# Reordering a software-pipelined correlation stage: statistics a step earlier, row products a step later, three value projections moved across a barrier

**Trace summary.** One profiled execution on the slowest core, in us unless ns is written; L12 is line 12 of the kernel. 1 busy time (PEld: TensorE's weight loads), 2 busy tenths in 40 slices (PEclk: granted clock), 3 DMA queues, 4 the chain that ended last, 5 costly groups with the idle time before them and its releaser, 6 DMA issues. The chain is left out here.

```text
span 1265.0 us, 24324 instructions
## 1 busy us (share of the span) xinstructions
PE 1094.9 (87%) x5989; PEld 751.6 (59%) x5990; DVE 772.6 (61%) x1895; ACT 446.6 (35%) x884; POOL 747.9 (59%) x970
## 2 busy tenths in 40 slices
PE   5889758999999998589999999998339999999995
PEld 4666545666666665346665666564226777777773
DVE  2887437888888888277888887874232232232321
ACT  1555211222222222245656565545012233332231
POOL 1555236666666666266568887877625656656552
PEclk8999978999999999789999999999559999999997
DMA  5576241110101100326665666562014444343332
GB/s 185 188 223 202 88 110 42 28 30 20 33 17 33 53 13 1 92 64 153 177 155 148 159 173 149 140 167 64 21 22 61 69 65 64 62 63 63 61 61 30
DMA packets 107913, 112.16 MB, mean 89 GB/s; under 512 B 27223, under 2 KB 94808, under 8 KB 107592
## 3 DMA queue, kind: packets, MB, share of 16 engines
q1 hardware_dynamic: 83856, 82.98, 24.7%
q0 software_dynamic: 18752, 19.84, 9.9%
q10 hardware_dynamic: 5248, 8.65, 2.4%
HBM read 74.49 MB, written 36.54 MB: 88 GB/s over the span
## 5 line engine op out<-in xcount | busy, mean ns | idle before, releaser
L1517 DVE TENSOR_REDUCE c_negmax<-c_ps_s 128x2 f32<-128x512 f32 x256 | 164.4, 682 | 51.2 <-PE c_ps_s L1744 50.8
L2068 PE MATMUL e_ps_h<-w,e_xT 128*128 x568 | 182.3, 464 | 1.5 <-ACT e_xT L1966 1.5
L1484 ACT ACTIVATE c_probs<-c_ps_t 128x1024 f32<-128x1024 f32 x128 | 131.1, 1024 | 101.1 <-PE c_ps_t L1756 100.1
L1053 PE MATMUL f_ps_h<-guT,b_qT 128*128 128x352 f32 x512 | 162.3, 471 | 3.8 <-ACT b_qT L903 3.7
L1943 POOL DMA_INDIRECT out_dram<-e_y,e_row x71 | 112.3, 1581 | 67.1 <-DVE e_y L2009 35.1
L2068 PEld LDWEIGHTS e_ps_h<-w,e_xT 128*128 128x128 f32 x568 | 103.2, 192 | 48.7 <-issue 3.9
L1769 PE MATMUL c_ps_o<-c_probs,c_va 128*32 128x256 f32 x1024 | 122.9, 387 | 10.2 <-POOL c_probs L1328 10.0
L1053 PEld LDWEIGHTS f_ps_h<-guT,b_qT 128*128 128x128 f32 x512 | 97.0, 194 | 57.8 <-issue 8.9
L1937 POOL DMA_INDIRECT e_x<-x3n,e_idx x71 | 69.7, 982 | 84.0 <-DVE e_idx L2015 77.1
L1064 PE MATMUL f_ps_d<-dnT,f_hqT 128*128 128x256 f32 (+1 forms) x384 | 97.3, 396 | 19.6 <-DVE x L983 16.6
L1742 PE MATMUL c_ps_s<-c_kst,c_qst 96*128 96x256 bf16 x512 | 97.3, 281 | 15.3 <-DMA r_w<-L_ffn_router_weight_dram 10.9
(11 more groups left out here) (301 smaller groups left out, 2081.7 us busy)
## 6 DMA issues: line engine op xcount, KB each, us to landing
k_parts<-a_kp SPq DMA_DIRECT2D x16, 384.0 KB, 3.6
c_kst<-k_parts SPq DMA_DIRECT2D x32, 192.0 KB
q_parts<-c_qp SPq DMA_DIRECT2D x16, 384.0 KB, 8.2
c_qst<-q_parts SPq DMA_DIRECT2D x32, 192.0 KB
w<-in_L_ffn_w_dram ACTq DMA_DIRECT2D x8, 704.0 KB, 5.2
c_qst<-in_x_dram SPq DMA_DIRECT2D x16, 256.0 KB, 2.8
x<-in_ctx_turned_dram SPq DMA_DIRECT2D x16, 256.0 KB, 3.1
c_qst<-in_ctx_heads_dram SPq DMA_DIRECT2D x16, 256.0 KB, 2.9
```

Source lines behind the costliest of these rows:

```text
L1053: a = nc.tensor.matmul(ps_h[:, q, 0:HALF], qT[:, p, t, c], k.guT[:, c, q * HALF:(q + 1) * HALF], start=(c == 0), stop=(c == CH - 1))
L1484: nc.scalar.activation(probs[:, g % 4], ps_t[:].rearrange("p h (t s) -> p h t s", t=TT), ACT.Exp).then_inc(exp_done, 1)
L1517: nc.vector.tensor_reduce(negmax[:, h], ps_s[:, j].rearrange("p (t s) -> p t s", t=TT), X, ALU.max, negate=True).then_inc(max_done, 1)
L2068: m = nc.tensor.matmul(ps_h[:, p, q, 0:EF], xT[:, p, c], w1[:, bass.ds(off + (c * 2 * EF + q * EF), EF)], start=(c == 0), stop=(c == CH - 1))
```

**Timings so far.**

- time, median of 3 runs: 1267.18 us (1264.74 to 1269.41)
- profiled execution, its own time: 1267.1 us
- its span in the trace: 1265.0 us
- mean granted TensorE clock: 0.947
- TensorE busy: 1094.9 us, 87%
- VectorE busy: 772.6 us, 61%
- ScalarE busy: 446.6 us, 35%
- GpSimd busy: 747.9 us, 59%

**Task.**

```
x = x + autocorrelation_attention(layernorm(x), ctx)      # changed here
x = x + fp4_ffn(layernorm(x))                              # its weights are quantised here
x = x + sliding_window_attention(layernorm(x), ctx)
x = x + mixture_of_experts(layernorm(x))

# autocorrelation_attention, x and ctx are (16, 256, 256)
corr = irfft(rfft(q) * conj(rfft(k)))         # circular correlation of q and k
mean_value = corr.mean(axis=(heads, channels))
index = top_k(mean_value.mean(batch), 5)      # the same 5 lags for all batches
out = sum_i softmax(mean_value[:, index])_i * roll(v, index_i) @ Wo.T + bo

# every row of the FFN weights, blocks of 16
scale = max(abs(w)) / 6;  w = grid_fp4(w / scale) * scale
```

**Modification.** Six things are done. (1) VectorE makes the variance three steps ahead, at the end of a step, and the shift directly behind the evacuation of g. (2) ScalarE takes the square root at the front of its step, and evacuates y a step later. (3) TensorE multiplies g with the context for the step before (`rows_of(n - 1)`), and the sums of skewed rows lie five steps back instead of four; g gets a second buffer. (4) The queue stores y and loads the skewed rows one step later. (5) The share of weights is quantised one pair ahead, the first share in front of step 0, none in the last two steps. (6) The first three of the eight put-off projections, their evacuation and the last projection's stand at the end of `stage_correlate`, not at the front of `stage_lags`. The two loops over steps have one iteration less and two steps more unrolled, on VectorE, ScalarE and GpSimd.

```diff
+EARLY_VALUES = 3
-        g = sb("a_g", [P, CH, S])
+        g = sb("a_g", [P, 2, CH, S])
@@ queue
                     if since(n, 3):
                         store_keys(n - 3, i - 2 + p, 1 - p)
-                        store_out(n - 3, i - 2 + p, 1 - p)
                     if since(n, 4):
-                        skewed(n - 4, i - 2, p)
+                        store_out(n - 4, i - 2, p)
+                    if since(n, 5):
+                        skewed(n - 5, i - 3 + p, 1 - p)
...
-                skewed(B - 4, B // 2 - 2, 0)
-                for n in range(B - 3, B):
-                    store_keys(n, n // 2, n % 2)
-                    store_out(n, n // 2, n % 2)
+                for n in range(B - 5, B):
+                    if n >= B - 3:
+                        store_keys(n, n // 2, n % 2)
+                    if n >= B - 4:
+                        store_out(n, n // 2, n % 2)
                     skewed(n, n // 2, n % 2)
@@ GpSimd
-                with pool.Fori(0, B // 2) as i:
+                settle_weights(0)
+                with pool.Fori(0, B // 2 - 1) as i:
                     for p in range(2):
                         rest(i * 2 + p, p)
                         low(i * 2 + p, p)
-                    settle_weights(i)
+                    settle_weights(i + 1)
+                for n in range(B - 2, B):
+                    rest(n, n % 2)
+                    low(n, n % 2)
@@ ScalarE
                 def step(i, p, n):
+                    if ahead(n, 2):
+                        std_of(n + 2)
                     key_high(n, i, p)
                     if ahead(n, 1):
                         transposed(n + 1, (p + 1) % 2)
                     if ahead(n, 2):
-                        std_of(n + 2)
+                        normed(n + 2, p)
                     key_middle(n, p)
-                    if ahead(n, 2):
-                        normed(n + 2, p)
-                    rows_out(n, i, p)
+                    if since(n, 1):
+                        rows_out(n - 1, i - 1 + p, 1 - p)
@@ VectorE
                 def step(i, p, n):
                     dve.wait_ge(g_done, n + 1)
-                    dve.wait_ge(y_done, n + 1)
+                    dve.wait_ge(y_done, n)
                     for c in range(CH):
-                        m = nc.vector.tensor_scalar(g[:, c], ps_g[:, c], k.kbias[:, c:c + 1], None, ALU.add)
+                        m = nc.vector.tensor_scalar(g[:, p, c], ps_g[:, c], k.kbias[:, c:c + 1], None, ALU.add)
                     m.then_inc(g_out, 1)
                     if ahead(n, 2):
-                        variance(i, p + 2, n + 2)
-                    if p == 0:
-                        scale_weights(i)
-                    else:
-                        stretch_weights()
+                        shift_of(n + 2, p)
                     if ahead(n, 2):
-                        shift_of(n + 2, p)
-                    if p == 1:
-                        dve.wait_ge(v_done, i + 1)
-                        k.projected(n, ps_v[:]).then_inc(v_out, 1)
+                        if p == 0:
+                            scale_weights(i + 1)
+                        else:
+                            stretch_weights()
+                    if p == 0 and since(n, 2):
+                        dve.wait_ge(v_done, i)
+                        k.projected(n - 1, ps_v[:]).then_inc(v_out, 1)
+                    if ahead(n, 3):
+                        variance(i, p + 3, n + 3)
...
+                variance(0, 2, 2)
                 dve.wait_ge(k.ffn_loaded, 16 * 5)
+                scale_weights(0)
+                stretch_weights()
                 steps(dve, step)
+                dve.wait_ge(v_done, B // 2)
+                k.projected(B - 1, ps_v[:]).then_inc(v_out, 1)
+                for m in range(EARLY_VALUES):
+                    dve.wait_ge(v_done, B // 2 + 1 + m)
+                    k.projected(2 * m, (ps_g, ps_x, ps_v)[m][:]).then_inc(v_out, 1)
@@ TensorE
                     m.then_inc(g_done, 1)
-                    if since(n, 4):
-                        k.sum_rows(pe, n - 4, i - 2, p)
                     if ahead(n, 1):
                         transposes(i, p + 1, n + 1)
-
-                    pe.wait_ge(ld_c[p], i * 16 + 16)
...
-                    if p == 1:
-                        after(pe, v_out, i)
-                        k.project(pe, n, ps_v).then_inc(v_done, 1)
+                    if since(n, 1):
+                        rows_of(n - 1)
+                    if since(n, 5):
+                        k.sum_rows(pe, n - 5, (n - 5) // 2, 1 - p)
...
+                rows_of(B - 1)
+                k.sum_rows(pe, B - 5, (B - 5) // 2, 1)
+                for m, ps in enumerate((ps_g, ps_x, ps_v)[:EARLY_VALUES]):
+                    if ps is ps_v:
+                        pe.wait_ge(v_out, B // 2)
+                    k.project(pe, 2 * m, ps).then_inc(v_done, 1)
@@ stage_lags, TensorE and VectorE
-                for m in range(3):
-                    project(m)
...
-                for m in range(3):
-                    projected(m)
```

More of the change, by code:

```diff
@@ L284, in steps @@
                 step(n // 2, n % 2, n)
-            with eng.Fori(0, B // 2 - 3) as i:
+            with eng.Fori(0, B // 2 - 4) as i:
                 for p in range(2):
                     step(i + 2, p, i * 2 + 4 + p)
-            for p in range(2):
-                step(B // 2 - 1, p, B - 2 + p)
+            for n in range(B - 4, B):
+                step(n // 2, n % 2, n)
         ahead = lambda n, d: not isinstance(n, int) or n + d < B
@@ L437, in _ @@
                 steps(act, step)
+                rows_out(B - 1, B // 2 - 1, 1)
             @block.vector
@@ L520, in transposes @@
                     m.then_inc(xT_done, 1)
+                def rows_of(n):
+                    i, p = divmod(n, 2)
+                    pe.wait_ge(ld_c[p], i * 16 + 16)
+                    pe.wait_ge(g_out, n + 2)
+                    pe.wait_ge(y_out, n + 1)
+                    for a in range(TT):
+                        for c in range(CH):
+                            turned = k.xr[:, n * TT + c].rearrange("p (a s) -> p a s", a=TT)
+                            m = nc.tensor.matmul(ps_y[:, 0:S], g[:, p, c, a * P:(a + 1) * P], turned[:, :, ::-1] if a == 0 else turned[:, ::-1, ::-1],
+                                                 start=(a == 0 and c == 0), stop=(a == TT - 1 and c == CH - 1))
+                    m.then_inc(y_done, 1)
+                    if p == 1:
+                        after(pe, v_out, i)
+                        k.project(pe, n, ps_v).then_inc(v_done, 1)
                 def step(i, p, n):
@@ L617, in project @@
                 def project(m):
-                    after(pe, v_out, m - 1)
+                    after(pe, v_out, m - EARLY_VALUES - 1)
                     k.project(pe, 2 * m, ps_v[:, m % 2]).then_inc(v_done, 1)
-                for m in range(3):
-                    project(m)
                 for c in range(CH):
@@ L662, in projected @@
                 def projected(m):
-                    dve.wait_ge(v_done, m + 1)
+                    dve.wait_ge(v_done, m - EARLY_VALUES + 1)
                     k.projected(2 * m, ps_v[:, m % 2]).then_inc(v_out, 1)
-                for m in range(3):
-                    projected(m)
                 dve.wait_ge(pe_done, 1)
```

**Outcome.** Slower: a run takes 1.3% more time than it did.

The changed kernel takes 1284.27 us (median of 4 runs, 1279.65 to 1286.86) against 1267.85 us for the kernel before: ratio 1.0126, 95% interval 1.0095 to 1.0157. It is slower by about 16 us. The execution that was profiled, the shortest of the four, took 1279.65 us, with a span of 1277.9 us and a mean granted TensorE clock of 0.938 (0.947 before).

What follows compares the result with a forecast made beforehand. The prediction took TensorE and VectorE, passing each step back and forth, to bound the six pairs, and TensorE to end the stage. It summed -3.4 + 3.5 - 4.2 = -4.1 us to 1263.0 us, range 1257.0 to 1268.5.

Steps and rivals of the forecast that it cites:

- The end: Score evacuation of step 14 to the lag stage's correction matmul: 17.7 us, 4.2 less; TensorE, not the queue, ends the stage.
- The early values: Three put-off projections, 7.07 us, ahead of the barrier fill TensorE's idle time while the queue's last transfer is issued.
- The weights ahead of step 0: One share of weight work moves before step 0, where 5.8 us are idle; VectorE reaches step 0 some 3.5 us later.
- The steps: Six pairs of correlate steps: 12.7 us a pair instead of 13.27, 3.4 us less in all, from VectorE's score waits.
- The strongest way to the other side: Key-store loop sets the pace: a pair of 13.9 us, 3.8 + 3.5 - 4.2, about 1270 us; slower overall given 0.06.

**Why the prediction was wrong.**

A time of 1263.0 us was forecast (range 1257.0 to 1268.5): 3.4 us less in six pairs of steps, 3.5 us more at the start, 4.2 us less at the end. Measured were 1284.3 us. In the traces the six pairs, from step 2 to step 14, took 0.3 us more, the start, from the stage's first row statistics to step 2, 2.3 us more, and the end, from step 14 to the first matmul of the lag sums, 4.5 us more. So the end missed its forecast by 8.7 us, the steps by 3.7, and the start was 1.2 us better.

**The end: this is the main cause of the slowdown, and the sign was wrong.** The forecast gave 17.7 us from the score evacuation of step 14 to the correction matmul of the lag stage, on the ground that TensorE and no longer the queue would end the stage. It took 26.48 us. This is the step of the forecast that failed: its gain of 4.2 us became a loss of 4.5. Storing y a step later puts one more store and skewed load of y (the load waits until the store has landed) into the queue's last stretch, and they stand in front of the store of the key parts of step 13. That store went out at 131.83 us; ScalarE's key split of step 15 needs its buffer and waited 3.52 us for it; and since y is now evacuated a step late, the y of step 14 stands behind this key split and its middle part on ScalarE. TensorE waited 4.08 us for it with the last row product, then ran that product in 3.75 us and the projection in 3.20 us instead of 1.96 and 1.89, and the three put-off projections, now in front of the barrier, came behind that. With the key stores of steps 13 and 14 moved ahead, and nothing else, the end took 19.92 us and the ratio to the kernel before fell from 1.0126 to 1.0034. The prediction looked at the queue's last transfer only, not at what a transfer in the middle of the queue frees for ScalarE.

A second term was put at nothing. With row products a step later, the row product and the projection of step 13 (1.89 us each) stand behind the scores of step 14 and so lengthen the end: with the key stores moved ahead it took 19.92 us, in the kernel before with the early values alone 16.06. The start has this work less, and with the weights in their steps it took 20.56 us instead of 22.15. This is read from the traces; no run tests it by itself.

**The early values were right.** Three projections in front of the barrier were forecast to fill idle time. In the kernel before this part alone gave a ratio of 0.9963 (0.9940 to 0.9985), and the end shrank from 21.94 to 16.06 us. In the changed kernel the late row product swallowed it: with the projections put back behind the barrier, the correction matmul started at about the same time (151.94 against 151.79 us).

**The weights ahead of step 0: the direction was right, the set-off was not seen through.** The forecast had VectorE 3.5 us later at step 0; it was 1.6 us later there (11.28 us after the first statistics, 9.72 before) and 2.3 us later at step 2. Between the two, the second share of weights waited 1.56 us for GpSimd, which was still at the first, and the score matmul of step 2 ran in 3.68 us at the low clock behind a wait of 4.22 us. Measured against the same kernel with the weights in their steps it cost 3.9 us at step 2 (24.43 against 20.56), and what the last two steps saved by it was not on the path of the end: with the weights in them the end took 25.26 us. Undoing this part alone gave a ratio of 1.0056 to the kernel before, and undoing it together with the late key store 0.9996 (0.9973 to 1.0019). The two costs are 26.48 - 19.92 = 6.6 us and 3.9 us of trace time, and the two undone together came out at 120.08 us from the first statistics to the correction matmul, where the sum gives 130.8 - 10.5 = 120.3. They add up to more than the loss of 7.1 us in this stretch (130.8 against 123.7), because the early values gain 5.9 us and the start without those weights 1.6, while the later row products lose 3.9.

**The steps: one wait was turned into others.** 12.7 us a pair were forecast, on the ground that normalising would no longer wait behind the weight arithmetic; 13.31 were measured, as before (13.27). VectorE does wait less for the scores, 3.4 us instead of 6.5 between 40 and 128 us. But the weights now begin directly behind the shift, and their buffers must first be released by GpSimd: this wait grew from 0.9 to 6.5 us in the same stretch. Before, the last projection's evacuation (0.68 us) and a longer wait for the scores stood there too and covered more of GpSimd's work. And ScalarE's wait moved by one link: for the shift it fell from 26.6 us to 2.3, but the square root now at the front of ScalarE's step waits for a variance that VectorE makes at the end of its own, behind the weights (28.4 us between 28 and 138 us). The transposed rows, and so TensorE's score matmul, stand behind it. The waits of VectorE in the changed kernel, 40 to 128 us:

```profile
DVE a_w_amax L473 <- POOL dn L379: 6.5, 6, 1.7
DVE a_g L498 <- PE a_ps_g L562: 3.4, 5, 1.2
```

These waits fall in front of the score matmul, and there the clock fell too. In the six pairs of the changed kernel three score matmuls ran at granted clocks of 0.51 to 0.55 and took 3.5 to 3.7 us instead of 1.9 to 2.0; in the kernel before none did, and one row product (3.19 us). The first two:

```profile
55.38 3.68 PE L562 MATMUL a_ps_g<-a_xnT,qk 128*128 128x256 f32 x8 [2.18 <-ACT a_xnT L419]
...
82.69 3.68 PE L562 MATMUL a_ps_g<-a_xnT,qk 128*128 128x256 f32 x8 [1.88 <-ACT a_xnT L419]
```

The clock alone doesn't explain the missing gain: with ScalarE's middle key part ahead of the normalising the stretch had a granted clock of 1.00 and still took 78.65 us.

The step of the prediction that failed here is that a wait removed would be time gained; that VectorE's order decides what GpSimd's work hides behind was left out. Which wait sets the pace is not shown: with the middle key part earlier the six pairs took 78.65 us, with the key stores ahead of the key loads in every step 78.18, while the kernel before took 76.70 with that same edit. Against the kernel before with the same edit, no trace shows a gain of the reordering in the steps. Keeping a second set of weight buffers was not tried.

**The strongest way to the other side**, that the loop of the key stores sets the pace, named the right resource and put it in the wrong place: it was to lengthen the pairs to 13.9 us, but the pairs kept their length and the store came late at the end of the stage. One of its grounds was not new: the key split stood ahead of the transposed rows in ScalarE's step before the change as well.

**What is left open.** The trace of the changed kernel has 8.7 us more up to the next stage, 1.7 of them in the lag stage, where a projection ran in 3.46 us instead of 1.99. The times differ by 16 us. From the first matmul of the next stage on no line was changed, yet this rest took 1100.6 us before, 1104.6 after, and between 1096.2 and 1112.8 in the traces of the variants. No cause was found for that, and about half of the 16 us is put down to no part of the change. With the late key store and the early weights both undone, the time fell by all of the 16 us, though the trace up to the next stage got only 10.7 us shorter.

**What to carry to other kernels.**

When a transfer is moved in an in-order queue, look at what stands behind it, above all at stores that free a buffer: their lateness appears on another engine, under the name of the transfer and not of its wait. A step shifted by one needs the loop's tail worked out as carefully as its middle, since there the same waits stand one behind the other with nothing to cover them. When work is made to run a step later, count what it adds behind the last step as well as what it takes from in front of the first. And a wait that disappears from one place is a gain only if it does not come back at the next: here 26.6 us for the shift came back as 28.4 us for the variance, and VectorE's wait for the scores as one for GpSimd, so look for it in the waits of all engines.

**What the hardware showed.**

The late start at the end cost twice. With TensorE's wait of 4.08 us the granted clock fell: it was 1.00 before the wait, 0.92 on average over it and 0.50 behind it (busy time in the changed kernel, with the granted clock behind GpSimd's column):

```profile
130.00:133.00 3.00, 3.00 (x15) 2.53 (x14) 0.88 (x2) 1.07 (x3) 1.34 (x2) 1.00 0.43 133
133.90:138.00 4.10, 0.04 (x1) 0.01 (x1) 0.00 (x0) 1.70 (x4) 1.54 (x2) 0.92 0.57 187
138.00:141.70 3.70, 3.68 (x9) 2.98 (x10) 0.00 (x0) 0.00 (x0) 0.77 (x1) 0.50 0.25 78
```

At 0.50, the lower of the two levels (1.2 GHz), the row product took 3.75 us; at full clock it took 1.96 in the kernel with the key stores ahead. The Trainium skill, TensorE: Matmul & The Clock Gate, section Part 1: The HAM clock gate, says that the idle engine falls back to 1.2 GHz and that there is no level between this and 2.4 GHz; the row of 0.50 agrees with the first, and 0.92 is a mean over a stretch in which the clock changed. A wait did not always lower the clock: behind one of 2.23 us at 67.4 us the score matmul ran in 1.99 us, behind one of 2.18 us at 53.2 us in 3.68.

In the queue's last stretch the skewed load was issued 2.0 to 2.9 us after the store of y that it waits for (142.45 to 144.46, 129.14 to 131.38, 132.34 to 135.19), and this is what held the queue. The Trainium skill, DMA: Bandwidth & Descriptors, section Anatomy of one DMA, gives about 2.0 us as the fixed cost of one transfer that GpSimd issues, most of it until the write is confirmed. These stores of 192 KB are issued by SyncE, for which that section has no figure; the trace has 2.0 us or more for them.
